# One transfer in place of several, for the broadcast rows, the rows brought back and the weights

### Which function is being tuned?

```python
def _L0_rec_ref(embeddings, W0, W1, W2):          # B, M, D = 2048, 32, 16; LAYERS = [64, 64, 64]
    x0 = embeddings
    xk = x0
    outs = []
    for W in (W0, W1, W2):
        xk = jax.nn.relu(jnp.einsum('bmd,bhd,mhk->bkd', x0, xk, W))
        outs.append(jnp.sum(xk, axis=2))
    return jnp.concatenate(outs, axis=1)
e = jnp.stack([tbl_0[ids[:, 0]], ..., tbl_31[ids[:, 31]]], axis=1)
z = _L0_rec_ref(e, L0_rec_W0, L0_rec_W1, L0_rec_W2)
z = z.reshape(z.shape[0], -1)
h = jnp.concatenate([z, dense_ctx], axis=1)
h = jnp.maximum(h @ W_top1 + b_top1, 0.0)
h = jnp.maximum(h @ W_top2 + b_top2, 0.0)
y = h @ W_top3
return y
```

### What was edited?

A unit of `kept` is loaded by one transfer in place of three, and field `r = 0` now stands on partitions 0 to 63 and `r = 1` on 64 to 127 (before: `r = 1` on 32 to 95). The rows brought back come by one transfer in place of four. Each layer's weights are laid out by partition on the host and come by one transfer in place of four, all of `w2s` ahead of the units. The counts that are waited for and the selectors follow.

```diff
-PARTS = [(1, 32, 96), (0, 0, 32), (0, 96, 128)]
...
-            return 16 * len(PARTS) * sum(m >= MADE for m in range(n % KEPT, n + 1, KEPT))
+            return 16 * sum(m >= MADE for m in range(n % KEPT, n + 1, KEPT))
...
-                for a in range(4):
-                    sp.dma_start(back[32 * a:32 * a + 32, s % 2, :], x0_rows[s]).then_inc(s_back[s % 2], 16)
+                sp.dma_start(back[:, s % 2, :],
+                             x0_rows[s:s + 1, :, :].to_broadcast([4, M, BLK])).then_inc(s_back[s % 2], 16)
...
-                for r, lo, hi in PARTS:
-                    row = 16 * r + GT * g
-                    sp.dma_start(
-                        kept[lo:hi, n % KEPT, :, :].rearrange("p a n -> p (a n)"),
-                        x0_rows[s:s + 1, row:row + GT, :].rearrange("s m n -> s (m n)")
-                        .to_broadcast([hi - lo, GT * BLK])).then_inc(s_kept[n % KEPT], 16)
-
-            def load_w(l, w, first=0, after=128):
-                for p in range(first, after, 32):
-                    r = [r for r, lo, hi in PARTS if lo <= p < hi][0]
-                    sp.dma_start(wk[l][p:p + 32, :, :],
-                                 w.rearrange("(r t) h k -> r h t k", r=2)[r, p % 64:p % 64 + 32])\
-                        .then_inc(s_w[l], 16)
+                rows = x0_rows[s].rearrange("(r m) n -> r m n", r=2)[:, GT * g:GT * g + GT, :]
+                sp.dma_start(kept[:, n % KEPT, :, :].rearrange("p a n -> p (a n)"),
+                             rows.rearrange("r m n -> r (m n)").unsqueeze(1)
+                             .to_broadcast([2, 64, GT * BLK])).then_inc(s_kept[n % KEPT], 16)
+
+            def load_w(l, w):
+                sp.dma_start(wk[l][:, :, :], w).then_inc(s_w[l], 16)
...
-            load_w(2, w2, 0, 64)
+            load_w(2, w2)
...
-                if n == PER + 2:
-                    load_w(2, w2, 64)
...
+    def laid(w):
+
+        return _np.asarray(w).reshape(2, M // 2, K, K).transpose(0, 2, 1, 3).reshape(128, M // 2, K)
```

More of the change, by code:

```diff
@@ L453, in split_high @@
             def split_high(s):
-                act.wait_ge(s_back[s % 2], 16 * 4 * ((s - TURNED) // 2 + 1))
+                act.wait_ge(s_back[s % 2], 16 * ((s - TURNED) // 2 + 1))
                 if s >= 2:
@@ L795, in contract @@
                 if (layer, q, i) == (2, 0, 0):
-                    pe.wait_ge(s_w[2], 16 * 4)
+                    pe.wait_ge(s_w[2], 16)
                 if t == 0 and s >= 2:
@@ L917, in _ @@
             warm(WARM[2], xp2)
-            pe.wait_ge(s_w[1], 16 * 4)
+            pe.wait_ge(s_w[1], 16)
             for n in range(LAST):
@@ L975 @@
     short = col[:, :64]
-    half_of = _np.zeros((1, 128), _np.int64)
-    for r, lo, hi in PARTS:
-        half_of[:, lo:hi] = r
+    half_of = col // 64
     turned = Q * (row % J) + row // NB, row % NB // J < 3
@@ L1002 @@
           dram("top", top), dram("w0_pairs", w0_pairs), dram("w0_all", w0_all),
-          dram("w1", _np.asarray(inputs["L0_rec_W1"])), dram("w2", _np.asarray(inputs["L0_rec_W2"])),
+          dram("w1", laid(inputs["L0_rec_W1"])), dram("w2", laid(inputs["L0_rec_W2"])),
           dram("ident", _np.eye(128, dtype=_np.float32)), dram("select", select), x0_rows, out)
```

### What does the profiler show before the change?

How to read it: one execution, slowest core, us unless ns; L and a number is a source line. 1 busy time by engine, 2 the same in 40 slices (tenths; PEclk the granted TensorE clock), 3 DMA queues, 4 the chain that set the end, 5 groups by cost and what they waited for, 6 DMA issues and landing times.

```text
span 239.2 us, 2777 instructions; the slowest of 8 cores (221.0 to 239.2 us)
## 1 busy us (share of the span) xinstructions
PE 190.8 (80%) x1016; PEld 75.0 (31%) x1016; DVE 159.6 (67%) x94; ACT 69.6 (29%) x150; POOL 102.9 (43%) x145
## 2 busy tenths in 40 slices
PE   0108770599989949979995699967999988999996
PEld 0102450144323312323322122322323423443765
DVE  0453299109999958839776808892779999956901
ACT  2003400253325333237203151406223303211502
POOL 3776076514758758725870170006304002200480
PEclk9999997569999997999999779997999999999999
DMA  6966979999965689959996799949999999200000
GB/s 122 221 51 150 207 125 228 210 220 190 301 92 156 80 187 233 231 89 262 269 257 135 143 199 184 188 84 229 204 223 211 219 229 215 58 0 0 3 3 0
DMA packets 21729, 38.31 MB, mean 160 GB/s; under 512 B 15426, under 2 KB 16724, under 8 KB 17620
## 3 DMA queue, kind: packets, MB, share of 16 engines
q1 hardware_dynamic: 19506, 36.55, 71.1%
q0 software_dynamic: 2048, 0.53, 3.3%
q10 hardware_dynamic: 162, 1.07, 1.7%
HBM read 37.60 MB, written 0.53 MB: 159 GB/s over the span
## 4 chain that ended last, share of the span: by engine, by line
DMA 33%; PE 21%; issue 18%; SPq 11%; POOL 9%; DVE 5%; ACT 1%; DVEq 0%; POOLq 0%
DMA x_rows<-emb 15%; DMA kept<-x_rows 10%; SPq L317 9%; PE accs L809 8%; DMA emb<-in_table,idx 7%; POOL emb L359 6%; PE acc L764 4%; PE accs L805 3%; PE quad L821 2%; SPq L306 2%; DVE prod L677 2%; POOL prod L415 2%; PE quad L748 1%; DMA ident<-in_ident 1%; DVE prod L672 1%
## 5 line engine op out<-in xcount | busy, mean ns | idle before, releaser
L809 PE MATMUL accs<-prod,w2s 128*64 128x512 f32 x224 | 112.1, 630 | 2.5 <-DVE prod L677 2.3
L809 PE MATMUL accs<-prod,w1s 128*64 128x512 f32 x224 | 111.2, 628 | 0.0
L677 DVE TENSOR_TENSOR prod<-kept,quad 128x2048 f32<-128x2048 f32 x31 | 71.1, 2295 | 36.0 <-DMA kept<-x_rows 17.7
L359 POOL DMA_INDIRECT emb<-in_table,idx x64 | 60.8, 949 | 34.3 <-issue 15.4
L677 DVE TENSOR_TENSOR prod<-kept,xp 128x2048 f32<-128x2048 f32 x29 | 66.3, 2287 | 9.9 <-ACT xp L507 3.9
L472 ACT ACTIVATE sq<-quad 128x512 f32<-128x512 f32 (+1 forms) x40 | 21.7, 554 | 84.4 <-PE quad L748 30.8
L809 PEld LDWEIGHTS accs<-prod,w1s 128*64 128x64 f32 x224 | 30.3, 143 | 45.8 <-issue 40.5
L764 PE MATMUL acc<-sq,u 128*64 128x256 f32 x128 | 24.1, 462 | 13.7 <-issue 7.9
L809 PEld LDWEIGHTS accs<-prod,w2s 128*64 128x64 f32 x224 | 29.6, 143 | 16.4 <-DVE prod L677 9.4
L396 POOL TENSOR_TENSOR zin<-zin 128x256 f32<-128x256 f32 (+2 forms) x24 | 11.7, 488 | 26.2 <-ACT zin L523 24.9
L748 PE MATMUL quad<-x,select 128*128 128x512 bf16 x32 | 13.4, 430 | 9.2 <-issue 7.8
(11 more groups left out here) (72 smaller groups left out, 118.3 us busy)
## 6 DMA issues: line engine op xcount, KB each, us to landing
kept<-x_rows SPq DMA_DIRECT2D x31, 512.0 KB
kept<-x_rows SPq DMA_DIRECT2D x62, 256.0 KB
top<-in_top ACTq DMA_DIRECT2D x1, 1026.0 KB
emb<-in_table,idx POOLq DMA_INDIRECT x64
back<-x_rows SPq DMA_DIRECT2D x16, 64.0 KB, 2.2
all_in<-in_w_all SPq DMA_DIRECT2D x1, 512.0 KB, 5.1
w1s<-in_w SPq DMA_DIRECT2D x4, 128.0 KB
w2s<-in_w SPq DMA_DIRECT2D x4, 128.0 KB
```

Source lines behind the costliest of these rows:

```text
L359: pool.indirect_dma_start(emb[:, s, j, :], None, table, bass.IndirectOffsetOnAxis(ap=idx[:, J * s + j:J * s + j + 1].bitcast(U32), axis=0) ...
L677: nc.vector.tensor_tensor(products_of(layer, q), kept[:, q % KEPT, :, :], x.unsqueeze(1).to_broadcast([128, GT, BLK]), ALU.mult).then_inc( ...
L809: last = mm(accs[64 * (layer - 1):64 * layer, s % 2, :], wk[layer][:, t, :], made, start=t == 0, stop=t == 15)
```

### How long did it take before?

| what | value |
|---|---|
| time, median of 3 runs | 238.46 us (238.43 to 240.42) |
| the profiled execution: its own time | 241.03 us |
| its span on the slowest core (cores: 221.0 to 239.2) | 239.2 us |
| busy PE, DVE, POOL, ACT | 190.8, 159.6, 102.9, 69.6 us |
| moved by DMA | 38.31 MB in 21729 packets, 160 GB/s over the span |
| queue of SyncE: 36.55 MB | 71.1% of 16 engines' span |
| chain that ended last: DMA, PE, SyncE issuing | 33%, 21%, 11% |

### Faster or slower?

The edit cost 192.5% of the run time.

The changed kernel takes 702.72 us (median of 4 runs, 702.45 to 702.89), the kernel before beside it 239.44 us. The ratio is 2.925, with a 95% interval of 2.898 to 2.951: nearly three times slower.

What follows compares the result with a forecast made beforehand. The kernel was taken to be bound in part by loads of `kept`, with two engines per unit after the change. Start 20, units 675, stores and rows brought back 25 and tail 40 gave 760 us, range 650 to 960.

Steps and rivals of the forecast that it cites:

- That the leading count sets the number of engines: Loads of units and `back`: the leading count sets the engines sharing a transfer, two for a unit, four for `back`.
- The time of a packet: Unit loads on two engines: 0.34 us per 8 KB packet, against 0.43 us in the fastest stretch before.
- the fifth: Packet time in unit loads: estimated a fifth less, as 14 of 16 idle engines on every core should ease contention.
- the term: Loading all 31 units: 1984 packets for each of two engines, 675 us at 0.34 us a packet.
- The rest of the sum: Time outside unit loads: about 20 us before the first unit, some 25 between units, some 40 after the last.
- The stores and rows brought back: Between units: the stores and rows brought back add some 25 us.
- The tail after the last unit: End of the kernel: some 40 us remain after the last unit.
- the start: Start of the kernel: about 20 us lie before the first unit.
- What was hidden: During unit loads: TensorE and VectorE hide inside the 760 us; no time was added for them.
- The rival: Units still dealt over 16 engines, pause after each store over 1 us shorter: about 234 us; faster by over 1% 0.09.

Runs made afterwards that it cites:

- units by halves: The changed kernel with each unit loaded by two transfers of 64 partitions, one for each half: 264.27 us (256.48 to 268.72), the 256.48 us run being compared.

### Why was the prediction right?

The main cause: a unit's source was written as 2 x 64 x 8 KB with the 2 outermost, so only two of the core's 16 DMA engines carried each 1 MB unit. A unit then takes 19.8 us, and 31 units are 614 us of a 700.6 us span. Three measurements show it. The kernel with the same single transfer and 64 outermost took 228.8 us; with 4 outermost it took 438.9 us; and with a unit by two transfers of 64 partitions each it took 264.3 us (256.5 at best), all against 702.7 us. The DMA share while units load is 0.13, 0.25 and 0.99 for a leading 2, 4 and 64, and the completion packets count two, four and sixteen engines for a unit.

**That the leading count sets the number of engines.** This was read before the run from one odd count: ScalarE's queue had 162 packets, which is 128 rows with 16 completions plus 17 rows with only one. It held. It could not be read from the bytes or from the number of transfers, and by those alone the change looks like a saving.

The Trainium skill ("DMA: Bandwidth & Descriptors", "Why a DMA increments its semaphore by 16 and not by 1") says that the largest count up to 16 that divides the slowest dimension of both access patterns is taken. The counts agree for 1, 2, 4 and 16 engines.

**The time of a packet.** The forecast took 0.34 us for 8 KB on one engine, a fifth below the 0.43 us of a fast stretch before, on the ground that 14 idle engines ease contention. The direction was right and the size a little off: 19.8 us for 64 packets is 0.31 us, 26.5 GB/s an engine. No row had given the fifth, so that it came this near was in part luck. The ground for it isn't shown either: four engines moved the same 26.5 GB/s each as two, 16 engines under single transfers over 128 partitions 19 to 20 GB/s each, and no run tells fewer busy engines from other causes. That made the term 614 us in place of 675 us, the largest part of the 57 us between forecast and result.

**The rest of the sum.** The stores and rows brought back were put at 25 us; they took about 40: the first unit was issued at 16.9 us, the last was used at 670.8 us, and 654 - 614 = 40. In the four rounds that bring rows back, the first unit came 6 to 12 us late; the 12 us round also held the 1 MB load of the top layers. Most of that is a pause and not the transfer: SyncE issues `back` only when the block's store has landed, behind the units on the same queue, and in the first of these rounds the queue moved 0 GB/s from 222 to 224 us and 22 GB/s in the 2 us after. With the rows brought back by four transfers over 16 engines the kernel took 697.6 us, 5.1 us less in all four rounds. The tail after the last unit was 30 us, not 40, and the start 17 us, not 20. 17 + 614 + 40 + 30 = 701.

**What was hidden.** VectorE's 160 us and TensorE's work lie inside the waits for units, as the forecast had it. TensorE's granted clock had a mean of 0.68 over the span, against 0.94 before, and its busy time grew from 190.8 to 263.5 us; while units load it is busy for 57 of 140 us and waits for the rest. So a slower TensorE is here a result and no cause.

**The rival.** It said 234 us if a unit were still dealt over 16 engines, by a shorter pause after each store. Its condition did not hold. The kernel in which one transfer does go over 16 engines, with the dimensions swapped, took 228.8 us, where the kernel before beside it took 244.9. So there is a saving, and a larger one than the rival had, but the order of dimensions that gives it puts the fields on other partitions than the products need. Units also loaded at a higher rate in it, 301 GB/s against 211 to 279 GB/s on the cores of the kernel before, and no run tells that from the saved issues.

**What stays open.** Why units on four engines load at about 60 to 90 GB/s after each transfer of rows brought back and at 106 GB/s later; that kernel took 438.9 us where 395 were expected. And why the rows brought back by one transfer cost as much as they do once units load on 16 engines: with units by halves the kernel took 256.5 us, with these rows by four transfers again 243.7 us, and about 3 us are lost after each of the four.

### What carries over to other kernels?

Before transfers are merged, look at the outermost dimension of both sides as written: a leading 2 or 4, a broadcast of 4 copies too, puts the whole transfer on two or four engines, and one transfer in place of three was here several times slower: 19.8 us for a unit of 1 MB with a leading 2, 9.9 us with a leading 4, and 3.5 us at the 301 GB/s of a leading 64. The profile shows it without an experiment: a DMA share near 2/16 or 4/16 while the queue is full, and completion packets that don't come to 16 for each transfer. With two or four engines busy each moved 26.5 GB/s here, so bytes divided by engines times that rate is a first estimate, and rather a low one (395 us were worked out for four engines, 438.9 measured). The merges that paid had 64 or 128 outermost and covered all 128 partitions.

### What was not expected?

A transfer's span of partitions matters even at 16 engines. While units loaded, with the DMA share near 1, transfers of 64 partitions moved 213 GB/s and single transfers of 128 partitions 301 and 314 GB/s. It is the same on every core: 213 to 220 GB/s in that window by halves, and 297 to 319 GB/s with single transfers on the cores that had a share of 0.99 or more. The kernel before loads a unit in parts of 64, 32 and 32 partitions. Its slowest core was near the lower rate in the window shown, while the other seven moved 226 to 279 GB/s in the same window of the same profile:

```profile
165.00:185.00 20.00, 20.00 (x82) 6.25 (x78) 14.08 (x7) 7.63 (x16) 6.72 (x15) 0.92 1.02 211
```

The Trainium skill ("SBUF — State Buffer", "Door 1: The DMA port swizzle") says that partitions 0 to 63 reach only 8 of SBUF's 16 ports and 64 to 127 the other 8, about 218 GB/s at most for either, and under "Can I just issue two DMAs to hit both halves?" that two transfers don't add up and only one over all 128 partitions reaches all ports. The halves' 213 GB/s and the 301 and 314 GB/s of 128 partitions agree. The kernel before does not fit the last of these: none of the transfers of a unit covers more than 64 partitions, and seven of its cores were above 218 GB/s. Its first part, partitions 32 to 95, reaches both sets of ports by that map. Its parts are also smaller than the halves, 256 and 512 KB, and still quicker, so the size of a transfer is not what holds the halves at 213 to 220 GB/s. No run changes the span of partitions alone.

A second thing: one transfer on four engines in a queue of transfers on sixteen cost 12.8 us in four uses (256.5 against 243.7 us with units by halves), though each use puts only 64 KB on an engine.
